# A first linear-attention layer, a group norm and an eight-head attention reordered at the head of a fused kernel on 8 cores

## What was changed

The first layer makes one product of 160 columns per chunk for K, Q and V; VectorE adds their biases while it copies them out of PSUM. The zero products around it are fewer (4, 4, 2 and 6 become 2, 2, 1 and 5; the last batch of 6 becomes 7). Three VectorE operations of the group norm are written as `scalar_tensor_tensor`. The value bias of the heads is added behind the attention, and the projection's bias is added to the residual by ScalarE, so that four one-row products and those of the value bias go. Queries and keys of all pairs share two banks and are copied out by ScalarE and VectorE in halves; the stacking of heads 4 to 7 follows the first scores. After that each step is done for two heads before the next step starts. The score folds of the third attention move behind the output of the second block.

```diff
...
-        Z0_BANK, V0_BANK, KV_BANK, SPQT_BANK, W0_BANK, W0T_BANK, GN_BANK = 0, 1, 2, 3, (4, 5), 6, 7
-        QK_BANK, STACK_BANK, V_BANK = (1, 0), (2, 3, 4, 5), 6
-        S1_BANK, ST1_BANK = (0, 1, 2, 3), (4, 5, 6)
-        U1_BANK, UT_BANK, LATE_BANK, AT_BANK, TOK_BANK = 7, 4, 2, (3, 6), (0, 1)
-        M_BANK = (4, 5, 2)
+        ZV_BANK, KV_BANK, SPQT_BANK, W0_BANK, W0T_BANK, GN_BANK = (0, 1), 2, 3, (4, 5), 6, 7
+        QK_BANK, STACK_BANK, V_BANK = (1, 0), (2, 3), 7
+        S1_BANK, ST1_BANK = (0, 1, 6), (4, 5, 2, 3)
+        U1_BANK, UT_BANK, LATE_BANK, AT_BANK, TOK_BANK = 7, 6, (0, 1), (4, 5), (2, 3)
+        M_BANK = (4, 5, 7)
...
-            keep_clock(4, GN_BANK)
-            pe.wait_ge(loaded["row"], 16)
-            pe.matmul(PS[:, Z0_BANK, 0:NCH * 2 * M0], ones[0:1, :],
-                      row[:, R_Z0:R_Z0 + 2 * M0].unsqueeze(1).to_broadcast([1, NCH, 2 * M0]), start=True, stop=False)
-            pe.matmul(PS[:, V0_BANK, 0:NCH * C], ones[0:1, :],
-                      row[:, R_V0:R_V0 + C].unsqueeze(1).to_broadcast([1, NCH, C]), start=True, stop=False)
+            keep_clock(2, GN_BANK)
             pe.wait_ge(loaded["a"], 16)
             for c in range(NCH):
-                i = pe.matmul(PS[:, Z0_BANK, 2 * M0 * c:2 * M0 * c + 2 * M0], x_in[:, P * c:P * c + P], in_a[:, A_Z:A_Z + 2 * M0],
-                              start=False, stop=(c == NCH - 1))
-            i.then_inc(z0_ready, 1)
-            for c in range(NCH):
-                i = pe.matmul(PS[:, V0_BANK, C * c:C * c + C], x_in[:, P * c:P * c + P], in_a[:, A_V:A_V + C],
-                              start=False, stop=(c == NCH - 1))
-            i.then_inc(v0_ready, 1)
-            keep_clock(4, GN_BANK)
-
+                i = pe.matmul(PS[:, ZV_BANK[c], 0:2 * M0 + C], x_in[:, P * c:P * c + P], in_a[:, A_Z:A_Z + 2 * M0 + C],
+                              start=True, stop=True)
+            i.then_inc(zv_ready, 1)
+            keep_clock(2, GN_BANK)
+
+            pe.wait_ge(loaded["b"], 16)
+            pe.wait_ge(sp_done, 1)
+            for c in range(NCH):
+                i = pe.transpose(PS[0:M0, SPQT_BANK, P * c:P * c + P], sp_t[:, c, M0:2 * M0], ident)
+            i.then_inc(spqt_ready, 1)
             pe.wait_ge(consts_ready, 2)
             pe.wait_ge(v0_done, 1)
-            pe.wait_ge(sp_done, 1)
             for c in range(NCH):
                 i = pe.matmul(PS[0:M0, KV_BANK, 0:C + 1], sp_t[:, c, 0:M0], v0[:, c, :], start=False, stop=(c == NCH - 1))
             i.then_inc(kv_ready, 1)
-            pe.wait_ge(loaded["b"], 16)
-            for c in range(NCH):
-                i = pe.transpose(PS[0:M0, SPQT_BANK, P * c:P * c + P], sp_t[:, c, M0:2 * M0], ident)
-            i.then_inc(spqt_ready, 1)
-            keep_clock(2, GN_BANK)
+            keep_clock(1, GN_BANK)
...
-            keep_clock(6, W0_BANK[0])
+            keep_clock(5, W0_BANK[0])
...
-            pe.wait_ge(x1_done, 1)
-            pe.matmul(PS[:, V_BANK, 0:NCH * C], ones[0:1, :], row[:, R_BV1:R_BV1 + C].unsqueeze(1).to_broadcast([1, NCH, C]),
-                      start=True, stop=False)
-            keep_clock(6, W0_BANK[0])
+            keep_clock(7, W0_BANK[0])
...
-                return pe.matmul(PS[:, STACK_BANK[p], T * side:T * side + T],
+                return pe.matmul(PS[:, STACK_BANK[part // 2], T * (p % 2):T * (p % 2) + T],
...
-                if h >= 4:
-                    pe.wait_ge(max1_done, h - 3)
-                elif h == 1:
-
-                    pe.wait_ge(klo_done, 1)
+                if h >= 3:
+                    pe.wait_ge(max1_done, h - 2)
                 p, at = h // 2, stack_rows(h)
-                if h == 2:
-                    pe.wait_ge(stack_dve, 1)
-                elif h % 2 == 0:
-                    pe.wait_ge(stack_act, max(p, 1))
-                for c in range(NCH):
-                    m = pe.matmul(PS[:, S1_BANK[h % 4], T * c:T * c + T], stack[at, p, 0, P * c:P * c + P], stack[at, p, 1, :],
+                pe.wait_ge(stack_act, p + 1)
+                pe.wait_ge(stack_dve, p + 1)
+                for c in range(NCH):
+                    m = pe.matmul(PS[:, S1_BANK[h % 3], T * c:T * c + T], stack[at, p, 0, P * c:P * c + P], stack[at, p, 1, :],
...
-                    pe.wait_ge(v1_done, 1)
-                elif h >= 3:
-                    pe.wait_ge(exp1_done, h - 2)
-                else:
-                    pe.wait_ge(stack_act, h + 2)
+                    pe.wait_ge(stack_act, PAIRS)
+                elif h == 3:
+                    pe.wait_ge(stack_dve, PAIRS)
+                elif h >= 4:
+                    pe.wait_ge(exp1_done, h - 3)
...
-            def values(h):
-
-                pe.wait_ge(exp1_done, h + 1)
-                p, i = h // 2, h % 2
+            def values(p):
+
+                if p == 0:
+                    pe.wait_ge(v1_done, 1)
+                pe.wait_ge(exp1_done, 2 * p + 2)
                 for k in range(NCH):
-                    for c in range(NCH):
-                        j = 2 * i + c
-                        m = pe.matmul(PS[VW * j:VW * j + VW, U1_BANK, P * p:P * p + P], v_s[:, k, h, :], p1[:, h % 4, k, P * c:P * c + P],
-                                      start=(k == 0), stop=(k == NCH - 1))
+                    for i in range(2):
+                        for c in range(NCH):
+                            j = 2 * i + c
+                            m = pe.matmul(PS[VW * j:VW * j + VW, U1_BANK, P * p:P * p + P], v_s[:, k, 2 * p + i, :],
+                                          p1[:, (2 * p + i) % 4, k, P * c:P * c + P], start=(k == 0), stop=(k == NCH - 1))
...
-            def residual():
-                for c in range(NCH):
-                    pe.matmul(tok_place(c), ones[0:1, :], row[:, R_BP:R_BP + C], start=True, stop=False)
-                    pe.matmul(tok_place(c), x1[:, P * c:P * c + P], ident, start=False, stop=False)
...
+                i = pick_part(Q_LO, p, q1_lo, False, p == 1)
+            i.then_inc(stack_ready, 1)
             pe.wait_ge(klo_done, 1)
             for p in range(2):
-                pick_part(K_LO, p, k1_lo, False, True).then_inc(stack_ready, 1)
-            for p in range(2, PAIRS):
-                pick_part(Q_HI, p, q1_hi, True, False)
-                pick_part(K_HI, p, k1_hi, False, False)
-                pick_part(Q_LO, p, q1_lo, False, False)
-                pick_part(K_LO, p, k1_lo, False, True).then_inc(stack_ready, 1)
+                i = pick_part(K_LO, p, k1_lo, False, p == 1)
+            i.then_inc(stack_ready, 1)
+
             max_scores(0)
             max_scores(1)
-            max_scores(2)
-            max_scores(3)
-            for c in range(NCH):
-                i = pe.matmul(PS[:, V_BANK, C * c:C * c + C], xn[:, P * c:P * c + P], wqkv1[:, 2 * C:3 * C], start=False, stop=(c == 1))
-            i.then_inc(pv_ready, 1)
             scores(0)
             scores(1)
-            for h in range(H1):
-                subtract_max(h)
-                if h + 4 < H1:
-                    max_scores(h + 4)
-                if h == 0:
-                    scores(2)
-                else:
-                    if h <= LAST:
-                        values(h - 1)
-                    if h + 2 < H1:
-                        scores(h + 2)
-                if h == 5:
-                    residual()
-            pe.wait_ge(max1_done, 7)
-            values_late(LAST)
-            to_tokens()
+            max_scores(2)
+            pe.wait_ge(stack_act, 2)
+            for p in range(2, PAIRS):
+                pick_part(Q_HI, p, q1_hi, p == 2, False)
+                i = pick_part(Q_LO, p, q1_lo, False, p == PAIRS - 1)
+            i.then_inc(stack_ready, 1)
+            pe.wait_ge(stack_dve, 2)
+            for p in range(2, PAIRS):
+                pick_part(K_HI, p, k1_hi, p == 2, False)
+                i = pick_part(K_LO, p, k1_lo, False, p == PAIRS - 1)
+            i.then_inc(stack_ready, 1)
+            subtract_max(0)
+            for c in range(NCH):
+                i = pe.matmul(PS[:, V_BANK, C * c:C * c + C], xn[:, P * c:P * c + P], wqkv1[:, 2 * C:3 * C], start=(c == 0), stop=(c == 1))
+            i.then_inc(pv_ready, 1)
+            subtract_max(1)
+            max_scores(3)
+            for i in range(PAIRS - 1):
+                if i + 2 < PAIRS:
+                    max_scores(2 * i + 4)
+                    max_scores(2 * i + 5)
+                scores(2 * i + 2)
+                scores(2 * i + 3)
+                subtract_max(2 * i + 2)
+                subtract_max(2 * i + 3)
+                values(i)
+            pe.wait_ge(max1_done, H1)
+            values_late(0)
+            pe.wait_ge(u1_done, 1)
+            for p in range(LAST // 2):
+                i = pe.transpose(PS[:, UT_BANK, P * p:P * p + P], u_s[:, p, :], ident)
+            i.then_inc(ut_ready, 1)
+            values_late(1)
+            pe.wait_ge(fold_done, 3)
```

(146 more changed lines are left out.)

35 lines of the change are left out of this document (10 added, 25 removed).

## What the kernel has to compute

```python
def L0(x, wq, bq, wk, bk, wv, bv, gamma):        # x: 8 images, c = 128, n = 256; m = 16
    Q = einsum('bcn,mc->bmn', xf, wq) + bq[None, :, None]
    K = einsum('bcn,mc->bmn', xf, wk) + bk[None, :, None]
    V = einsum('bcn,oc->bon', xf, wv) + bv[None, :, None]
    gate = (max(xf, axis=-1) + mean(xf, axis=-1))[:, :, None]
    V = gate * V
    Qf = softplus(Q).transpose(0, 2, 1)
    Kf = softplus(K)
    KV = einsum('bmn,bcn->bmc', Kf, V)
    norm = 1.0 / einsum('bnm,bm->bn', Qf, sum(Kf, axis=-1) + 1e-6)
    wval = einsum('bnm,bmc,bn->bcn', Qf, KV, norm)
    return x + gamma * wval

def L1(x, gn_gamma, gn_beta, w_qkv, b_qkv, w_proj, b_proj):   # 32 groups, 8 heads of 16
    xn = group_norm(x, 32) * gn_gamma + gn_beta
    q, k, v = split(einsum('oc,bct->bot', w_qkv, xn) + b_qkv)
    attn = softmax(einsum('bhdt,bhds->bhts', q, k) / sqrt(16))
    a = einsum('bhts,bhds->bhdt', attn, v)
    return x + einsum('oc,bct->bot', w_proj, a) + b_proj

x = L1(L0(x))            # then, on tokens:
# t += attention(ln(t)); t += moe(ln(t)), 8 experts; t += attention(ln(t)), 8 heads; t += wavelet_ffn(ln(t))
```

## The kernel as it stood

| | us |
|---|---|
| time, median of 2 runs (range) | 111.73 (110.91 to 112.54) |
| profiled execution: its own time | 107.37 |
| profiled execution: span of the slowest core, number 6 (all cores) | 105.4 (102.8 to 105.4) |
| granted TensorE clock, mean over the span: core 6, cores 1 and 3 | 0.968, 1.000 |
| on core 6, from the start of the span: input first read by VectorE | 3.20 |
| first product of the first layer with data starts | 5.72 |
| first product with the values (KV) starts | 9.43 |
| normalised input of the second block written | 19.66 |
| first subtraction of a head's maximum starts | 26.89 |
| last one starts | 38.84 |
| second block's output read by its statistics | 43.15 |

### Its profile

The page is one execution under the profiler, slowest core; times in us unless marked ns, Lnnn a source line. Parts: engine busy times, 40 slices in busy tenths (PEclk is TensorE's granted clock), DMA queues, the critical chain, the costliest instruction groups (busy, mean ns, idle before and its releaser), DMA issues.

```text
span 105.4 us, 1931 instructions; the slowest of 8 cores (102.8 to 105.4 us)
## 1 busy us (share of the span) xinstructions
PE 97.8 (93%) x702; PEld 85.0 (81%) x702; DVE 59.9 (57%) x190; ACT 47.5 (45%) x113; POOL 24.1 (23%) x51
## 2 busy tenths in 40 slices
PE   3999959699999999989899999999999999999990
PEld 2886748578767678977689999989999999998890
DVE  5403387435952024636484852479478989878921
ACT  4020201036523322457345954671579777771640
POOL 6416289899990000000000000000500000000000
PEclk9999998558999999999999999999999999999999
DMA  3999999930000000000000000000000000000001
GB/s 79 160 272 321 282 350 336 285 129 0 0 0 0 0 0 6 0 3 3 0 0 6 0 0 0 0 0 6 0 0 0 0 6 0 0 3 0 0 0 50
DMA packets 2058, 6.06 MB, mean 57 GB/s; under 512 B 241, under 2 KB 1025, under 8 KB 1794
## 3 DMA queue, kind: packets, MB, share of 16 engines
q1 hardware_dynamic: 2048, 5.95, 18.8%
q10 hardware_dynamic: 2, 0.00, 0.0%
HBM read 5.82 MB, written 0.13 MB: 56 GB/s over the span
## 4 chain that ended last, share of the span: by engine, by line
PE 85%; DVE 10%; issue 2%; ACT 1%; POOL 1%; DVEq 0%; ACTq 0%; POOLq 0%
PE PS L380 9%; PE PS L678 7%; PE PS L760 4%; PE PS L751 3%; PE PS L772 3%; PE PS L502 3%; PE PS L450 3%; PE PS L491 3%; PE PS L483 3%; PE PS L469 2%; PE PS L440 2%; PE PS L531 2%; PE PS L662 2%; PE PS L763 2%; PE PS L667 2%; PE PS L663 2%
## 5 line engine op out<-in xcount | busy, mean ns | idle before, releaser
L380 PE MATMUL PS<-zeros 128*128 128x128 f32 x112 | 17.6, 308 | 0.4 <-ACT mo L892 0.4
L380 PEld LDWEIGHTS PS<-zeros 128*128 128x128 f32 x112 | 16.0, 219 | 1.5 <-issue 1.4
L370 POOL TENSOR_TENSOR xs_hi<-xs,zeros 128x256 fp32r<-128x256 f32 x1 | 0.7, 724 | 42.2 <-DVE xs L1118 42.2
L875 ACT ACTIVATE p<-PS 128x512 f32<-128x512 f32 x8 | 4.8, 597 | 8.3 <-PE PS L491 8.3
L678 PE MATMUL PS<-w,hT 128*128 128x128 f32 x64 | 8.4, 278 | 0.0
L678 PEld LDWEIGHTS PS<-w,hT 128*128 128x128 f32 x64 | 7.7, 192 | 0.5 <-issue 0.5
L939 ACT ACTIVATE hT<-PS,in_b 128x256 f32<-128x256 f32 x16 | 6.6, 470 | 3.0 <-PE PS L678 3.0
L1203 DVE SCALAR_TENSOR_TENSOR tok<-PS,comb,tok 128x128 f32<-128x128 f32 x16 | 4.9, 347 | 5.3 <-PE PS L678 5.3
L963 ACT ACTIVATE p<-PS,mn 128x256 f32<-128x256 f32 x16 | 6.7, 473 | 1.1 <-DVE mn L1224 0.6
L1062 DVE TENSOR_REDUCE mx<-PS 128x2 fp32r<-128x512 f32 x8 | 5.2, 685 | 3.4 <-PE PS L469 3.4
L346 POOL TENSOR_TENSOR wfold<-wraw 128x1143 f32<-128x1143 f32 x3 | 6.3, 2091 | 0.0
(11 more groups left out here) (257 smaller groups left out, 228.8 us busy)
## 6 DMA issues: line engine op xcount, KB each, us to landing
w<-dram_w SPq DMA_DIRECT2D x2, 1024.0 KB, 13.8
wraw<-dram_wv SPq DMA_DIRECT2D x1, 576.0 KB, 6.2
woT<-dram_wo SPq DMA_DIRECT2D x1, 576.0 KB, 7.8
wraw<-dram_wq SPq DMA_DIRECT2D x1, 576.0 KB, 9.5
wraw<-dram_wk SPq DMA_DIRECT2D x1, 576.0 KB, 10.5
wf1raw<-dram_wf SPq DMA_DIRECT2D x1, 256.0 KB, 14.4
wf<-dram_wf SPq DMA_DIRECT2D x1, 256.0 KB, 14.6
in_a<-dram_a SPq DMA_DIRECT2D x1, 208.0 KB, 2.4
```

Source lines behind the costliest of these rows:

```text
L380: pe.matmul(PS[:, bank, 0:P], zeros[:, 0:P], zeros[:, 0:P], start=True, stop=True)
```

## Measured

Run time went down by 4.9%.

The kernel takes 103.06 us (median of 13 runs, 102.38 to 103.67), against 110.18 us before (median of 10 runs, 107.69 to 112.54). The ratio is 0.951, with a 95% interval of 0.942 to 0.960. Both kernels have executions in which the cores of one die show a lower clock and the time is some per cent longer: medians and ranges count all executions, ratios and their intervals leave those out. The profiled execution took 102.72 us, where that of the kernel before took 107.37; its slowest core, number 3, spans 100.8 us instead of 105.4.

The account below looks back on a forecast made before the run. The prediction took TensorE in program order, with short waits for VectorE and ScalarE, as the bound up to the second block's output. Gains 3.5 + 2.6 + 3.4 - 0.5 = 9.0 us from 111.7 gave 102.7 us, range 99.8 to 106.0.

Parts of the forecast that it names:

- the heads: Head attention: two heads at a time take about 2.8 us instead of 3.7; 3.4 us gained up to the block's output.
- The step on the group norm: Second block's group norm: three VectorE operations in another form take 0.2, 0.48 and 0.48 us, a gain of 2.6 us.
- The step on the first layer: First layer: fewer zero and one-row products in TensorE's queue, KV product done at 7.5 instead of 10.5; 3.5 us gained.
- The clock term: TensorE's granted clock: fewer zero products may lower it, a shorter group norm raise it; 0.5 us lost, small new waits included.
- The feared way to a slower kernel: Head attention: TensorE holds the lower clock throughout, some 12 us of work doubles, about 114.7 us; chance of slower 0.02.

## Review

### Why the prediction came near, and which of its steps failed

**The total.** The forecast of 102.7 us lies beside the measured 103.06 us, but that is in good part luck, as its errors cancelled. It counted a gain of 9.0 us from a median of 111.7 (two runs); with ten runs the median was 110.2, and the measured gain is 7.1 us between medians, 5.4 us by the ratio of 0.951. The first layer and the group norm were counted at 6.1 us and brought the normalised input 0.3 us forward; the heads were counted at 3.4 us and gave 5.2; the loss by the clock was counted at 0.5 us and was larger; and the base was 1.5 us high.

**The main cause of the gain is the head attention on TensorE, two heads at a time.** Between the first subtraction of a maximum and the block's output, cores at full clock went from 16.26 to 11.04 us, 5.2 us of the 5.7 us by which their spans differ (102.8 and 97.1). With the heads put back to one at a time on TensorE the kernel took 107.18 us instead of 103.06 (105.85 instead of 102.72 in the profiled executions), and the stretch took 14.6 us on cores at full clock: so the pairing is 3.6 of the 5.2 us, and the rest lies in the one-row products that went, the stacking that moved and one change of product kind less a head, which were not taken apart. The forecast was 3.4 us for the heads, its step being that a pair takes 2.8 us instead of 3.7. It takes 1.91. The sum missed two things, and the starts in the trace show both. Each change between kinds of product (64 rows in, 128 by 128, 32 columns out) leaves 0.20 us between the last start of one kind and the first of the next (30.737 to 30.940): a pair changes kind three times, where two single heads changed eight times in the old order. And products in different partition groups run at the same time: the scores of an even and an odd head, whose rows lie in different halves of the array, start 0.006 us apart, and the values of a pair start four at a time instead of two, 0.11 us from round to round, so that sixteen take 0.57 us where eight took 0.56. By this reading, which no run took apart further, five changes less make 1.0 us, the scores of two heads at once about 0.4, and the values four at a time 0.35 (0.55 us less for them, 0.2 of it a change): about the 1.8 us by which a pair became shorter (3.70 to 1.91). The Trainium skill, TensorEngine Tiling (Array Packing), section Key Properties, says that a change of tiling mode drains the engine and that tiles execute independently; the trace agrees, and prices the change at 0.20 us and the round at 0.11 us.

**The step on the group norm failed.** The forecast took 2.6 us from giving three operations another form, because an operation of that form had taken 0.48 us beside GpSimd's fold. That operation read its main tensor from PSUM and had started 0.27 us ahead of the fold (13.36 and 13.63); the three read two tensors from SBUF. The measured gain is nil: with the old forms back the kernel took 103.48 us against 103.06. In the changed kernel the subtraction of the mean still lasted 1.40 us, and a one-element operation 1.97 us instead of 0.21, until GpSimd's folds ended; on another core the mask in its new form lasted 1.95 us instead of 0.18. The subtraction in its old form, with one tensor and one scalar per partition, waited as well (1.77 us). What decides is whether the operation meets a fold, not which of the two forms it has. The Trainium skill, SBUF — State Buffer, section Who interferes with whom, has this rule: an instruction of VectorE with two SBUF inputs, or in a two-port mode, contends with a GpSimd instruction that reads SBUF, and the later one waits for the whole of the other. The trace agrees: the 1.97 us operation ended 0.01 us behind the 2.09 us fold.

**The step on the first layer was right in its direction and wrong in its size.** It counted 3.5 us. The first layer's output started at 11.6 to 12.2 us instead of 12.9 to 14.6, about 1.5 us earlier. The product with the values did start 2.4 us earlier (7.07 instead of 9.43), of 3.0 us counted up to there. Behind it the layer lost time again, as TensorE came to its full speed later. In the kernel before, the halves of its zero products fell from 0.21 to 0.11 us between 10.3 and 12.8 us on seven of eight cores; in the profiled execution of the changed kernel on none before 14.0. The one core of before that was as slow all through the layer started its output at 14.63, so at equal speed the layer became some 2.7 us shorter (an estimate, against 12.0 on average after the change). On the one core that was at full speed early (value product 0.62 us instead of 1.04), in the run with the folds held back, the output started at 9.81, which is 3.7 us ahead of the average of before. TensorE's queue lost zero products and one-row products there alike; which of them delays the full speed, no run tried.

**Of even the 1.5 us only 0.3 reached the next stage, because the group norm ended with the folds.** The normalised input came at 18.6 to 19.5 us, before at 18.6 to 19.7. With the folds held back in both kernels it came at 16.1 (after) and 17.0 us (before) on average, so the first layer and the group norm together are worth 0.9 us once GpSimd is out of the way. The reading that failed was to treat each long operation as a cost of its own. They were waits for GpSimd's two folds, which run back to back (13.52 to 15.61 and 15.92 to 18.01 us on core 3) from when the load of wq has landed (waited for until 13.35).

**The clock term was too small.** The forecast counted 0.5 us of added loss for the clock and small waits together. With the earlier first layer and the pinned end of the group norm, TensorE stood idle for about 3 us ahead of the Q/K product on most cores; its granted clock then fell to 0.50, for some 10 us on the slowest core, which was 3.7 us longer (100.8) than the only one that kept its clock (97.1). In the kernel before, the slowest core was 2.6 us longer than one at full clock (105.4 and 102.8), so what was added is 1.1 us. Twelve more products with zeros in that gap brought all but one core back to 0.997 or more and the time to 100.18 us. The Trainium skill, TensorE: Matmul & The Clock Gate, section Part 1, describes this clock as gated by the engine's recent activity and halved when that is missing; the trace agrees with 1.00 on core 0, which had no idle time there, and 0.50 on core 3 in the same run. The idle time alone does not settle it: with one head at a time a core stood idle there for 3.05 us and kept 1.000. The feared way to a slower kernel, the low clock through the whole head attention, did not come about: the clock was back at about 28 us.

**What the change left behind.** Holding the folds of wq and wk until the normalised input is written took the changed kernel to 97.40 us, and the kernel before to 103.37 us. The first shows that contention and the clock drop behind it cost the changed kernel 5.7 us; the second, that the same one line was worth about as much as the whole change. With that line in both kernels the change is worth 6.0 us, of which 0.9 lie ahead of the normalised input and nearly all the rest in the heads.

### What to carry to other kernels

When several operations of one engine are long and each ends with an operation of GpSimd, they are waits for it, which another form does not shorten, and an earlier start only if it gets the stage through ahead of GpSimd's next operation: 1.5 us earlier gained 0.3 us here, while cores that were 3 us earlier gained over 2. It is surer to move GpSimd's work behind the stage, and then to look at the clock again. Small products on TensorE are best grouped by kind, with neighbours that use different rows or columns of the array: a change of kind cost 0.20 us here, and a round of four products for two heads took the 0.11 us of a round of two for one. A stage that is made shorter and still ends at the same time leaves TensorE idle, and the low clock then charges the stage behind it.

### What the runs showed of the hardware that was not expected

- With the eight value products of one head written ahead of the eight of the other, they still started four at a time, within 0.04 us, as in the interleaved order.
- In the first layer the granted clock reads 1.00 from 0 to 15 us on every core, while a half of a zero product took about 0.21 us, and 0.11 us later on. The granted clock does not tell of the low speed at the start; the durations do.
- The two-operation form costs more than the simple one where nothing contends: 0.48 us against 0.35 (subtraction of the mean) and 0.41 (affine) on 256 elements.
